# A graph attention layer on eight cores: score column b made per chunk of heads, identity through DRAM, first comparisons inside pass 0, and a rebuilt output stage

**Trace summary.** One profiled execution on the slowest core, in us unless ns is written; L12 is line 12 of the kernel. 1 busy time (PEld: TensorE's weight loads), 2 busy tenths in 40 slices (PEclk: granted clock), 3 DMA queues, 4 the chain that ended last, 5 costly groups with the idle time before them and its releaser, 6 DMA issues.

```text
span 760.8 us, 18736 instructions; the slowest of 8 cores (746.1 to 760.8 us)
## 1 busy us (share of the span) xinstructions
PE 679.7 (89%) x7688; PEld 586.9 (77%) x7688; DVE 517.4 (68%) x979; ACT 532.1 (70%) x922; POOL 20.8 (3%) x17
## 2 busy tenths in 40 slices
PE   2359889899769999999999998899999999699985
PEld 1237666566558999999999997889999999667852
DVE  4868656566269868757777666676786676839528
ACT  4136666567599988888766876777778878969302
POOL 0630000000000000000000000000000000000000
PEclk9769989999989999999999999999999999989998
DMA  7717798889444433333464476674353443800104
GB/s 208 264 56 222 218 294 256 279 297 306 146 142 125 120 105 113 98 113 103 114 188 109 155 199 234 201 224 157 117 169 124 156 152 112 248 16 2 57 0 166
DMA packets 37333, 121.11 MB, mean 159 GB/s; under 512 B 4208, under 2 KB 7280, under 8 KB 37248
## 3 DMA queue, kind: packets, MB, share of 16 engines
q1 hardware_dynamic: 37248, 119.91, 50.5%
HBM read 96.80 MB, written 23.10 MB: 158 GB/s over the span
## 4 chain that ended last, share of the span: by engine, by line
PE 48%; issue 22%; DVE 10%; ACT 9%; DMA 8%; SPq 1%; POOL 1%; POOLq 0%; DVEq 0%; ACTq 0%
PE acc L524 22%; PE yb L442 8%; PE yb L443 8%; PE yb L444 8%; DMA wst<-w_out 7%; ACT m L642 5%; DMA seq_x<-w_out_split 2%; DVE stats L744 2%; DVE wst L781 1%; ACT wst L623 1%; DVE hT L768 1%; POOL m L419 1%; ACT vals L653 1%; SPq L387 1%; DVE seq_y L994 1%
## 5 line engine op out<-in xcount | busy, mean ns | idle before, releaser
L642 ACT ACTIVATE m<-arow,bs 128x512 int8<-128x512 f32 x512 | 319.5, 707 | 0.0
L524 PE MATMUL acc<-vals,m 128*128 128x130 f16 x4096 | 250.2, 220 | 1.3 <-DVE acc_sb L892 1.3
L524 PEld LDWEIGHTS acc<-vals,m 128*128 128x128 fp8e4 x4096 | 244.2, 97 | 4.1 <-issue 1.5
L442 PE MATMUL yb<-wx,hT 128*128 128x336 f16 (+2 forms) x512 | 152.1, 297 | 25.4 <-DVE wx L964 15.3
L443 PE MATMUL yb<-wx,hT 128*128 128x336 f16 (+2 forms) x512 | 152.0, 297 | 0.0
L444 PE MATMUL yb<-wx,hT 128*128 128x336 f16 (+2 forms) x512 | 151.7, 296 | 0.0
L442 PE MATMUL yb<-wy,hT 128*128 128x256 f16 (+1 forms) x512 | 134.0, 262 | 6.9 <-DVE seq_y L803 6.9
L443 PE MATMUL yb<-wy,hT 128*128 128x256 f16 (+1 forms) x512 | 134.0, 262 | 0.0
L444 PE MATMUL yb<-wy,hT 128*128 128x256 f16 (+1 forms) x512 | 133.9, 262 | 0.0
L653 ACT ACTIVATE vals<-prod 128x520 f16<-128x520 f32 x128 | 75.1, 638 | 56.0 <-PE acc L524 47.9
L873 DVE SCALAR_TENSOR_TENSOR vals<-vals,prod 128x520 f16<-128x520 f16 x128 | 83.5, 693 | 3.3 <-ACT vals L653 3.3
(11 more groups left out here) (96 smaller groups left out, 618.8 us busy)
## 6 DMA issues: line engine op xcount, KB each, us to landing
hT<-hT_by_tile SPq DMA_DIRECT2D x96, 512.0 KB, 4.0
m<-x SPq DMA_DIRECT2D x32, 512.0 KB, 5.7
hT_by_tile<-hT SPq DMA_DIRECT2D x32, 512.0 KB, 7.4
vals<-adj SPq DMA_DIRECT2D x16, 512.0 KB, 7.3
arow<-a_by_head SPq DMA_DIRECT2D x16, 256.0 KB, 5.4
wst<-w_out SPq DMA_DIRECT2D x8, 512.0 KB, 7.0
w_out_split<-wst SPq DMA_DIRECT2D x8, 512.0 KB, 3.1
seq_x<-w_out_split SPq DMA_DIRECT2D x8, 512.0 KB, 9.6
```

Of the source, the lines that this page charges most:

```text
L442: pe.matmul(y, left[:, 0, k, :], hi[:, k, c0:c1], start=k == 0, stop=False)
L524: i = pe.matmul(acc[:, it, m * 2 * DC:(m + 1) * 2 * DC], mask[:, j, it * P:(it + 1) * P], vals[:, u % V_SLOTS, j, m].rearrange("p x d -> p ...
L642: i = act.activation(m1[:, u % M1_SLOTS, j, :].bitcast(I8), arow[:, h % AROW_SLOTS, :], ACT.Sign, bias=bs[:, h, b * BLK + j:b * BLK + j + 1])
```

**Timings so far.**

| what | before |
|---|---|
| time, median of 3 runs (lowest to highest) | 767.14 us (766.06 to 772.94) |
| profiled execution: its time, span of its slowest core | 762.66 us, 760.8 us |
| spans of the eight cores | 746.1 to 760.8 us |
| PE busy | 679.7 us (89%) |
| ACT busy | 532.1 us (70%) |
| DVE busy | 517.4 us (68%) |
| POOL busy | 20.8 us (3%) |
| chain that ended last, by engine | PE 48%, issue 22%, DVE 10%, ACT 9%, DMA 8% |
| moved by DMA | 121.11 MB, mean 159 GB/s |

**Reference program.**

```python
h = jnp.maximum(_layernorm(x, axis=-1), 0.0)          # x: 4096 x 1024
seq = (h @ W_seq).reshape(N, H, DH)                    # H = 16 heads of DH = 64
score1 = jnp.einsum('nhd,d->hn', seq, a1)
score2 = jnp.einsum('nhd,d->hn', seq, a2)
scores = score1[:, :, None] + score2[:, None, :]
scores = jax.nn.leaky_relu(scores, negative_slope=0.2)
scores = scores + (1.0 - adj)[None, :, :] * -65500.0   # adj: 4096 x 4096, zeros and ones
attn = jax.nn.softmax(scores, axis=-1)
hidden = jnp.einsum('hij,jhd->ihd', attn, seq).reshape(N, D_IN)
hidden = hidden @ W_out + b_out
out = x + jax.nn.elu(hidden)
```

**Patch.**

- b is made chunk by chunk: each pass has its chunk's columns of wa beside its heads (325, 260, 260 and 195 columns instead of 336, 256, 256 and 192). VectorE makes wa from the staged rows of W_seq; W_seq is loaded chunk by chunk. Pass 0 makes b of its first two tiles later, with small products into other banks.
- The maximum of b, its all-reduce over the partitions and the two exponentials are made at the end of each pass for that chunk. After every pass, the last too, three items carry no unit of attention.
- The identity is no longer made by affine_select on GpSimd: a row of 1 and 128 zeros per partition is stored in DRAM and read back with a row length of 128. These DMAs, and those of a1 and a2, are issued by ScalarE.
- x tiles are staged in hidT instead of m1, so comparisons of units 0 to 2 run inside pass 0, one column tile at a time. The masks have their own schedule.
- The adjacency is converted on GpSimd instead of ScalarE, 12 loads from tile 4 on and four at the end of pass 0.
- W_out is split in pass 3, straight into parts of seq_x whose heads are done, with no trip through DRAM. 72 of its products stand ahead of the last twelve units and 12 before the last two, instead of between them.
- b_out enters the accumulation on TensorE as two one-row products; x - 1 is scaled by GpSimd beforehand; in the output stage ScalarE makes exp(min(y, 0)) from PSUM by Relu and Exp while VectorE makes the rest in two operations.

```diff
-BCOL = CH[0] * DH
-COLS = (BCOL + H,) + tuple(n * DH for n in CH[1:])
+BCOL = tuple(n * DH for n in CH)
+COLS = tuple(n * DC for n in CH)
...
         first, n = NB * H0[c - 1], NB * CH[c - 1]
-        lag = LAG if c == 1 else 0
         for i in range(n):
-            at[first + i] = c * T + lag + i * (T - lag) // n
+            at[first + i] = c * T + LAG + i * (T - LAG) // n
             items[at[first + i]][1] = first + i
+    items += [[None, None] for _ in range(LAG)]
     for u in range(NB * H0[NP - 1], UNITS):
         at[u] = len(items)
         items.append([None, u])
-    def ahead(lead, early):
-        made = [[] for _ in items]
-        for u in range(UNITS):
-            made[at[u - lead] if u >= lead else early[u]].append(u)
-        return made
-    compared = ahead(COMPARE_LEAD, (T - 3, T, T + 1, T + 2))
-    return items, at, compared, ahead(LEAD, (T, T + 2))
-ITEMS, AT, COMPARED, MADE = plan()
+    compared, masked, made = ([[] for _ in items] for _ in range(3))
+    for u in range(UNITS):
+        h, b = divmod(u, NB)
+        c = CHUNK[h]
+        join = (c + 1) * T
+        known = c * T + BLK * (b + 1)
+        if u < 3:
+            for j in range(BLK):
+                compared[min(known + 1 + j, T)].append((u, j))
+        else:
+            n = T + u - 2 if u <= COMPARE_LEAD else max(at[u - COMPARE_LEAD], known + (b == NB - 1))
+            compared[n] += [(u, j) for j in range(BLK)]
+        masked[at[u - LEAD] if u >= LEAD else T - LEAD + u].append(u)
+        i = u - NB * H0[c]
+        made[at[u - LEAD] if i >= LEAD else join + 1 + i].append(u)
+    return items, at, compared, masked, made
...
+ADJ_AT = tuple(4 + 2 * n for n in range(ADJ_EARLY)) + tuple(range(T - 3, T + 1))
+W_AT = {6 + 2 * k: (1, k) for k in range(K)}
+W_AT |= {T + 4 + 2 * k: (2, k) for k in range(K)}
+W_AT |= {2 * T + 4 + 2 * k: (3, k) for k in range(K)}
+W_AT |= {3 * T + n: (4, k) for k, n in enumerate((2, 4, 11, 13, 19, 21, 26, 28))}
+WA_AT = {n + 1: c for n, (c, k) in W_AT.items() if k == K - 1 and c < NP} | {1: 0}
+WO_HEADS = (CH[0] - 1, H0[2], H0[2] + 1, H0[2] + 2)
...
+                pool.memset(diag, 0.0).then_inc(zeroed, 1)
                 pool.wait_ge(zeroed, 1)
-                pool.affine_select(out=ident[:], in_=ident[:], compare_op=ALU.not_equal, fill=1.0, base=0,
-                                   pattern=[[-1, P]], channel_multiplier=1).then_inc(ident_made, 1)
-                pool.memset(seq_x[:, :, :, DH:DC], 1.0).then_inc(ones_made, 1)
-                pool.wait_ge(a12_loaded, 32)
-                for k in range(K):
-                    pool.wait_ge(w_loaded[k], 16)
-                    pool.wait_ge(w_rest[k], 16)
-                    if k >= WA_SLOTS:
-                        pool.wait_ge(wa_made, k - WA_SLOTS + 1)
-                    pool.tensor_tensor(wa_prod[:, k % WA_SLOTS], w_stage[:, k, :].rearrange("p (h d) -> p h d", h=H),
-                                       a12[:, 1:2, :].to_broadcast([P, H, DH]), ALU.mult).then_inc(wa_prod_made, 1)
-                pool.wait_ge(wa_prod_made, K)
-                pool.wait_ge(whi_made, 2 * K)
-                pool.wait_ge(wlo_made, 2 * K)
-                pool.memset(seq_y[:, :, :, DH:DC], 1.0).then_inc(ones_made, 1)
-                pool.wait_ge(top_made, 1)
-                pool.partition_all_reduce(top_all[:], top[:], P, RMAX).then_inc(top_all_made, 1)
+                pool.memset(diag[:, 0:1], 1.0).then_inc(diag_made, 1)
+                for s in seqs:
+                    pool.memset(s[:, :, :, DH:DC], 1.0).then_inc(ones_made, 1)
+                pool.memset(ones_row[:], X_SCALE).then_inc(ones_row_made, 1)
+                def make_adj(n):
+                    if n < ADJ_EARLY:
+                        pool.wait_ge(adj_loaded[n % ADJ_SLOTS], 16 * (n // ADJ_SLOTS + 1))
+                        stage = adj_stage[:, n % ADJ_SLOTS]
+                    else:
+                        pool.wait_ge(late_loaded[n - ADJ_EARLY], 16)
+                        stage = adj_late[:, n - ADJ_EARLY]
+                    pool.tensor_scalar(adjT[:, n * ADJ_CHUNK:(n + 1) * ADJ_CHUNK, :], stage, float(EDGE), None, ALU.mult
+                                       ).then_inc(adj_made, 1)
+                def top_of_all(c):
+                    hs = slice(H0[c], H0[c] + CH[c])
+                    pool.wait_ge(top_made, c + 1)
+                    pool.partition_all_reduce(top_all[:, hs], top[:, hs], P, RMAX).then_inc(top_all_made, 1)
+                for n in range(ADJ_CHUNKS - 2):
+                    make_adj(n)
+                top_of_all(0)
+                for n in range(ADJ_CHUNKS - 2, ADJ_CHUNKS):
+                    make_adj(n)
+                for c in range(1, NP - 1):
+                    top_of_all(c)
+                def scale_own(t):
+                    pool.wait_ge(own_loaded[t], 16)
+                    pool.tensor_scalar(own[t], own[t], -1.0, 1.0 / Y_UNSCALE, ALU.add, ALU.mult).then_inc(own_made, 1)
+                pool.wait_ge(bias_loaded, 16)
+                pool.tensor_scalar(bias_parts[:, 0, :], bias, W_SCALE, None, ALU.mult).then_inc(bias_hi_made, 1)
+                pool.wait_ge(bias_hi_made, 1)
+                pool.tensor_scalar(bias, bias, W_SCALE, None, ALU.mult).then_inc(bias_scaled, 1)
+                pool.wait_ge(bias_scaled, 1)
+                pool.tensor_tensor(bias_parts[:, 1, :], bias, bias_parts[:, 0, :], ALU.subtract).then_inc(bias_made, 1)
+                scale_own(2)
+                scale_own(3)
+                top_of_all(NP - 1)
+                scale_own(0)
+                scale_own(1)
...
-                def project_b0():
-                    pe.wait_ge(y0_taken, 1)
-                    hi, lo = weights(0)
-                    left = hT[:, 0]
-                    for k in range(K):
-                        for part, w in ((0, hi), (0, lo), (1, hi)):
-                            i = pe.matmul(yb[:, 0, BCOL:COLS[0]], left[:, part, k, :], w[:, k, BCOL:COLS[0]],
-                                          start=False, stop=k == K - 1 and part == 1, skip_group_check=True)
+                def project_b():
+                    pe.wait_ge(wa_lo_made, 1)
+                    for t in range(FIRST_B):
+                        for k in range(K):
+                            i = multiply(acc[:, 1 + t, 0:CH[0]], hT[:, t], k, weights(0), BCOL[0], COLS[0])
                     i.then_inc(b0_done, 1)
...
+                        if k == 0:
+                            pe.wait_ge(bias_made, 1)
+                            pe.wait_ge(ones_row_made, 1)
+                            for x in range(2):
+                                pe.matmul(o, ones_row[:], bias_parts[:, x, n * BANK:(n + 1) * BANK], start=x == 0, stop=False)
+                        pe.matmul(o, left[:, 0, :], w[:, 0, :], start=False, stop=False)
...
+                    if n == TAIL:
+                        pe.wait_ge(aT_taken, NP)
+                        pe.wait_ge(y_taken, Q - T)
+                        pe.wait_ge(b_taken, Q)
+                        for k in range(K - 2):
+                            for t in range(2):
+                                project_out(t, k)
                     if u is not None:
                         attend(u)
-                        k = projected_behind(u)
-                        if k is not None:
-                            if k == 0:
-                                pe.wait_ge(y_taken, Q - T)
-                                pe.wait_ge(aT_taken, NP)
+                        if u == UNITS - 3:
                             for t in range(2):
-                                project_out(t, k)
-                pe.wait_ge(acc_free, 2 * H)
+                                project_out(t, K - 2)
+                pe.wait_ge(acc_free, 2 * H - 1)
...
+                def powers(c):
+                    hs = slice(H0[c], H0[c] + CH[c])
+                    act.wait_ge(diff_made, c + 1)
+                    for m, power in enumerate((ALPHA, 1.0)):
+                        act.activation(ex[:, m, hs], diff[:, 0:CH[c]], ACT.Exp, scale=power).then_inc(ex_made, 1)
...
+                act.wait_ge(diag_made, 1)
+                act.dma_start(diag_d, diag).then_inc(diag_stored, 16)
+                act.dma_start(a12[:, 0, :], a1.partition_broadcast(P)).then_inc(a12_loaded, 16)
+                act.dma_start(a12[:, 1, :], a2.partition_broadcast(P)).then_inc(a12_loaded, 16)
+                act.wait_ge(diag_stored, 16)
+                act.dma_start(ident[:], diag_d.rearrange("a b -> (a b)")[0:P * P].rearrange("(p n) -> p n", n=P)
...
+                act.wait_ge(wlo_made, K * (NP + 1))
                 for i, (t, c0, c1) in enumerate(PIECES):
+                    e = e_sb[t % 2][:, c0:c1]
+                    act.wait_ge(o_done, i + 1)
+                    if t >= 2:
+                        act.wait_ge(res_made, t - 1)
+                    act.activation(e.rearrange("p (n c) -> p n c", c=BANK), o_ps[t][:, c0 // BANK:c1 // BANK, :], ACT.Relu,
```

(128 more changed lines are left out.)

349 lines of the change are left out of this document (161 added, 188 removed).

**Effect.** The kernel now needs 3.7% more time.

The changed kernel takes 798.68 us (median of 4 runs) beside 766.6 us before: ratio 1.037, 95% interval 1.028 to 1.047. The profiled execution took 801.61 us, with spans of 788.3 to 799.6 us on the eight cores. The page shows core 2; I compare core 0 with core 0 (794.1 us after, 760.8 us before), because core 2 was granted a clock of 0.928 and core 0 one of 0.956.

A forecast was written before the change was run, and what follows sets the result against it. PE was taken to bound the kernel almost everywhere, so only its standstills and slow running after them could be won: 767 - 16 - 4 - 6 - 3 + 6 = 744 us, range 725 to 761.

The forecast's parts named there:

- Start: At the kernel's start, TensorE's waits for wa_lo (15.3 us) and the identity (14.4 us) would shrink, winning 16 us.
- Rest of pass 0: In pass 0, ScalarE sheds adjacency work and load waits, so PE's small halts behind it shrink: 4 us won.
- First join: At the first join, ScalarE's first comparisons are already done, so PE no longer runs half idle: 6 us won.
- W_out without the trip through DRAM: In passes 2 and 3, W_out no longer goes through DRAM: 3 us won.
- Tail: Last twelve units and output: the 8.0 us W_out wait goes, but ScalarE sets the pace: counted as 0.
- Joins for each chunk: At every join, an own maximum, exponentials, three-item pause and small VectorE copies cost 2 us each, 6 us in all.
- The strongest way to slower: GpSimd's fetch moves to the first all-reduce (13 us); three later joins and tail lose 7 us each: 785 us, chance 0.06.

**Why the prediction was wrong.**

The forecast was 744 us, a gain; the kernel came out at 798.68 us (795.75 us without the execution at a lower clock), a loss of 3.7% by the ratio, against 766.6 us before.

A join is the place where one pass over a chunk of heads ends and the next begins. Tiles are counted through all four passes, 32 each, and all stretches are those of core 0.

**Main cause.** GpSimd's change between two kinds of work, from elementwise operations to the all-reduce of b's maximum and back, costs it 7 to 12 us here each time, and the change put two such changes on the path at the first join. While GpSimd waited for no other engine and no DMA, 12.4 us passed between an adjacency conversion and the first all-reduce and 6.7 us between that and the next conversion; TensorE was busy 6.8 of 20 us meanwhile. With the last four adjacency conversions moved to VectorE, and nothing else changed, the kernel took 778.76 us, by the ratios 17 us less, and the stretch over that join (tile 31 to 40) went from 72.1 to 53.8 us. That is the largest single part of the loss; of it the two pauses are 19.1 of the 27.6 us between the maximum and the last conversion, and conversions that stood in the way 8.2. Two further parts were each measured alone at 7 to 8 us: W_out's splits together with GpSimd's bias operations inside the third join, and the block of 72 output products ahead of the last twelve units. With the conversions on VectorE, the splits and the bias later and the output products between the units again, all three together, the kernel took 765.98 us, as before the change (ratio 0.999).

**Point by point.**

- *Start: 16 us won.* Tile 4 came 10.9 us earlier. The mechanism was right for one of the two waits (TensorE's wait for wa, the product of W_seq and a2, shrank from 15.3 to 2.6 us) and wrong for the other. The identity through DRAM was no faster, 16.2 us instead of 14.4, and with affine_select put back tile 4 came 2 us earlier; VectorE, with wa to make, was busy 18.5 of 20 us between 20 and 40 us.
- *Rest of pass 0: 4 us won.* It was 4.3 us. No run isolates the shorter waits on ScalarE that were to give it.
- *First join: 6 us won.* This is the step that failed. It lost 17.9 us. The forecast looked at ScalarE's queue, which the early comparisons were to relieve, and booked the adjacency conversions only as time that ScalarE is rid of; what GpSimd, which got them, then had to run around the all-reduce was put at nothing. Even with the late conversions moved to VectorE the stretch took 53.8 us against 54.2 before, so the 6 us did not come either.
- *W_out without the trip through DRAM: 3 us won in passes 2 and 3.* From tile 40 to tile 96, the rest of passes 1 and 2, TensorE took as long as before (275.5 and 275.4 us), and pass 3 took 139.4 instead of 122.5 us. The splits left pass 2 and went to pass 3, whose projections are the narrowest; the first two stood inside a join, beside GpSimd's operations on b_out. With these put later the four tiles at the join took 21.7 instead of 28.7 us, and pass 3 130.2.
- *Tail: 0.* From the last projection to the last head's sums it lost 12.6 us. That 72 products ahead hold back the mask slots was said, and then priced at nothing against the 8.0 us wait that went. With the products laid between the units again this stretch took 81.2 instead of 87.4 us; before the change it took 74.8.
- *Joins for each chunk: 6 us lost.* With those three edits together, pass 3 still took 130.2 us against 122.5, and the stretch from the last projection to the last head's sums 81.3 against 74.8. So what is left of making b chunk by chunk, pauses and start-up of a chunk included, costs up to 14 us there. Cutting W_out's splits to 32 columns took only 1.7 us off pass 3, so they are not it.
- *The strongest way to slower* was GpSimd's pause moving to the first all-reduce, 13 us, and later joins and a tail of 7 us each, 785 us in all, with a chance of 0.06 for slower by over 1%. The pause at the first all-reduce was real, with 12.4 us; it got too small a chance. The second pause, back to conversions, was not seen at all. That the 13.1 us of pause ahead of the select in the kernel before are the same thing isn't shown, as said below.

**What stays open.** How the 7.7 us that are left in pass 3 with all three edits divide between the three-item pause, the going back and forth between VectorE and ScalarE at a head's start, and the small copies; no kernel without the pause was run. Why the select needed 13.1 us in one program and nothing in another isn't settled: with the identity made by memset and select in the otherwise changed kernel, GpSimd changed kind at the same place and the select ran at once. So neither the select nor a change of kind alone explains the 13.1 us.

**What to carry to other kernels.**

Read GpSimd's queue as a list of kinds of operation: count the changes of kind, and see that each falls where the engine is idle for 13 us anyway. A cross-partition reduction that everybody waits for should have no elementwise work just ahead of or behind it. When work is moved out of a stage, price it in the stage that it goes to, on the engine that gets it, and at the moment where it lands: W_out's first splits and three one-partition operations cost about 8 us at a join and not in the middle of a pass. A long block of independent matmuls that fills a wait can starve the pipeline behind it if it also holds back the slots of that pipeline; smaller pieces between the units cost 6 us less here. Time a stage on the engine that sets its pace: one late copy on VectorE made pass 3 of the kernel before look 2.7 us shorter than TensorE's own products show.

**What the runs showed of the hardware.**

- A change of kind on GpSimd, with nothing else to wait for, showed on core 0 of the changed kernel as 12.4 us to the all-reduce and as 6.7, 11.0 and 6.8 us back to elementwise operations. On its eight cores the first two took 7.8 to 12.4 and 6.7 to 10.4 us. The Trainium skill ("GPSIMD Engine Reference", Architecture, Instruction dispatch) states about 6 us for the first call into freshly loaded code; 6.7 and 6.8 us are near that and the other two are well above, so the traces decide.
- Such a change hides in idle time: with the late conversions on VectorE, GpSimd stood idle for 13.2 us behind its last conversion, and the all-reduce then followed the maximum at once (0.1 us).
- One-partition operations of 1024 elements on GpSimd took 2.6 to 2.8 us, as long as the conversions to uint8 with 128 partitions (2.77 us) and longer than a float32 one with 128 partitions (1.05 us); VectorE's multiply beside one went from 0.36 to 1.09 us.
- affine_select on 128 x 128 took 0.29 us and started 1.4 us into the program; the store of a small pattern, the wait and the load back had the identity ready for PE only at 13.9 to 18.2 us on the eight cores. Without them PE started at 10.4 to 11.7 us.
- The all-reduce over the partitions itself took 0.39 us for 5 columns and 0.40 us for 16.
